# Softmax sums of an attention block: two f32 copies gathered by f32 matmuls, or added, split into f16 parts and gathered by f16 matmuls

### What does this kernel compute?

```python
mu = jnp.mean(x, axis=1, keepdims=True)            # x: (4, 256, 64, 64)
var = jnp.var(x, axis=1, keepdims=True)
x_flat = ((x - mu) * rsqrt(var + EPS)).reshape(B, C, H * W)
correlation = einsum('bcn,bcm->bnm', x_flat, x_flat)      # 4096 x 4096 per image
attn = softmax(correlation, axis=-1)
context = einsum('bcm,bnm->bcn', x_flat, attn).reshape(B, C, H, W)
s = mean(context + x, axis=(2, 3))
h = relu(s @ w1.T + b1)
cw = sigmoid(h @ w2.T + b2)
out = x + gamma * (context * cw[:, :, None, None])
```

### What does the change do?

`whole_sums` adds the two f32 copies of a block's sums on VectorE; `high_sums` makes a scaled f16 copy of the result on ScalarE; `low_sums` makes the f16 rest on VectorE. `gather_sums` then reads these two f16 parts in place of the two f32 copies: eight matmuls for a block where there were eight f32 ones. The last two tiles (`Z_LATE = 2`) are no longer added by DMA: the last gather reads their f16 high and low parts from the rings, so it has 24 f16 matmuls. There is one `z_pair` buffer, so `high_sums(i)` waits for gather i - 1. In the own stage the gathers of blocks 0 to 2 move one tile later, their `own_sums` one tile later, their spreads to the place before the context of the next tile, and `normalise_context` of blocks 0 and 1 one tile later and of block 2 behind the last context add.

```diff
+    Z_LATE = 2
     z_copy, z_prior, newest = {}, {}, {}
     for tile in by_v:
+        if tile.v >= len(by_v) - Z_LATE:
+            continue
         z_copy[tile.v] = tile.t % Z_COPIES
         z_prior[tile.v] = newest.get((tile.blk, z_copy[tile.v]))
         newest[tile.blk, z_copy[tile.v]] = tile.v
...
-        zones = sb("zones", [P, 1], F32)
+        zones = sb("zones", [P, 2], F16)
+        z_pair = sb("z_pair", [P, 2, BLK], F16)
...
-            nc.gpsimd.memset(zones[:], float(2.0 ** -ZS)).then_inc(consts, 1)
-            pool.wait_ge(consts, 5)
+            nc.gpsimd.memset(zones[:, 0:1], float(2.0 ** (Z_FIT - Z_DOWN))).then_inc(consts, 1)
+            nc.gpsimd.memset(zones[:, 1:2], float(2.0 ** -Z_DOWN)).then_inc(consts, 1)
...
-                if tile.v is not None:
+                if tile.v in z_copy:
                     add_sums(tile)
...
+            def high_sums(i):
+
+                act.wait_ge(zt_done, i + 1)
+                if i:
+                    act.wait_ge(zs_done, i)
+                nc.scalar.activation(z_pair[:, 0, :], zsum[:, 0, cols(i)], ACT.Copy, scale=float(2.0 ** -Z_FIT)
+                                     ).then_inc(zh_done, 1)
...
+                if tile.k >= OWN0 and (tile.k - OWN0 - 7) % TPB == 0 and tile.k >= OWN0 + 7:
+                    high_sums((tile.k - OWN0 - 7) // TPB)
...
+            high_sums(QB - 1)
...
+            def whole_sums(i):
+
+                for s in range(Z_COPIES):
+                    dve.wait_ge(*added(newest[i, s]))
+                nc.vector.tensor_tensor(zsum[:, 0, cols(i)], zsum[:, 0, cols(i)], zsum[:, 1, cols(i)], ALU.add
+                                        ).then_inc(zt_done, 1)
+
+            def low_sums(i):
+
+                dve.wait_ge(zh_done, i + 1)
+                nc.vector.scalar_tensor_tensor(z_pair[:, 1, :], zsum[:, 0, cols(i)], float(2.0 ** -Z_FIT), z_pair[:, 0, :],
+                                               ALU.mult, ALU.subtract).then_inc(zl_done, 1)
+
             def own_sums(i):
 
 
                 dve.wait_ge(zs_done, i + 1)
                 nc.vector.reciprocal(rz[:], ps[:, side_bank(i), 0:TPB]).then_inc(rchain, 1)
                 dve.wait_ge(rchain, 3 * i + 1)
-                nc.vector.tensor_copy(rz_pair[:, 0, :], rz[:]).then_inc(rchain, 1)
+                up = float(2.0 ** (ZS - Z_DOWN))
+                nc.vector.tensor_scalar(rz_pair[:, 0, :], rz[:], up, None, ALU.mult).then_inc(rchain, 1)
                 dve.wait_ge(rchain, 3 * i + 2)
-                nc.vector.tensor_tensor(rz_pair[:, 1, :], rz[:], rz_pair[:, 0, :], ALU.subtract).then_inc(rchain, 1)
+                nc.vector.scalar_tensor_tensor(rz_pair[:, 1, :], rz[:], up, rz_pair[:, 0, :], ALU.mult, ALU.subtract
+                                               ).then_inc(rchain, 1)
...
-                if after > TPB and after % TPB == 1 and after // TPB <= QB - 1:
+                if after >= 3 and after % TPB == 3 and after < QB * TPB - 1:
+                    whole_sums(after // TPB)
+                if after >= TPB and after % TPB == 0:
+                    low_sums(after // TPB - 1)
+                if after == QB * TPB - 4:
+                    whole_sums(QB - 1)
+                if after == QB * TPB - 2:
+                    low_sums(QB - 1)
+                if after > TPB and after % TPB == 2 and after // TPB <= QB - 1:
                     own_sums(after // TPB - 1)
                 if after == QB * TPB - 1:
                     own_sums(QB - 1)
-                if after > TPB and after % TPB == 3 and after // TPB <= QB - 1:
-                    normalise_context(after // TPB - 1)
+                if after >= 2 * TPB and after % TPB == 0:
+                    normalise_context(after // TPB - 2)
             normalise_context(QB - 1)
...
-                for s in range(Z_COPIES):
-                    pe.wait_ge(*added(newest[i, s]))
+                pe.wait_ge(zl_done, i + 1)
 
                 if i == QB - 1:
-                    pe.wait_ge(sub_done, by_v[-1].v)
+                    pe.wait_ge(el_done, by_v[-1].v + 1)
                     pe.wait_ge(copy_done, copies_by(by_v[-1]))
                 elif i:
                     pe.wait_ge(cn_done, CH * i)
                 else:
                     pe.wait_ge(gchain, 1)
                     pe.wait_ge(xsum_done, 1)
+                late = [tile.v % RING for tile in by_v[len(by_v) - Z_LATE:]] if i == QB - 1 else []
+                parts = [(z_pair[:, a, :], zones[:, 0:1]) for a in range(2)]
+                parts += [(ring[:, r, :], zones[:, 1:2]) for r in late for ring in (eh_ring, el_ring)]
                 for t in range(TPB):
-                    for s in range(Z_COPIES):
-                        last = nc.tensor.matmul(ps[:, side_bank(i), t:t + 1], zsum[:, s, i * BLK + t * P:i * BLK + (t + 1) * P],
-                                                zones[:], start=(s == 0), stop=(s == Z_COPIES - 1))
+                    for n, (part, one) in enumerate(parts):
+                        last = nc.tensor.matmul(ps[:, side_bank(i), t:t + 1], part[:, t * P:(t + 1) * P], one,
+                                                start=(n == 0), stop=(n == len(parts) - 1))
                 last.then_inc(zs_done, 1)
...
+                if after > TPB and after % TPB == 3:
+                    spread_sums(after // TPB - 1)
                 if k - LAG == TILES - 1:
                     gather_sums(QB - 1)
...
-                if after >= TPB and after % TPB == 0:
+                if after >= TPB and after % TPB == 1:
                     gather_sums(after // TPB - 1)
-                if after >= TPB and after % TPB == 2:
-                    spread_sums(after // TPB - 1)
             spread_sums(QB - 1)
```

More of the change, by code:

```diff
@@ L28 @@
 ZS = ES + 12
+Z_DOWN, Z_FIT = 12, 5
 VAR_SAFE = 1e-3
@@ L317, in attention_gate_kernel @@
         w_done = sem("w_done")
+        zt_done = sem("zt_done")
+        zh_done = sem("zh_done")
+        zl_done = sem("zl_done")
         zs_done = sem("zs_done")
@@ L398, in _ @@
             nc.gpsimd.memset(ones16[:], 1.0).then_inc(consts, 1)
-            nc.gpsimd.memset(zones[:], float(2.0 ** -ZS)).then_inc(consts, 1)
-            pool.wait_ge(consts, 5)
+            nc.gpsimd.memset(zones[:, 0:1], float(2.0 ** (Z_FIT - Z_DOWN))).then_inc(consts, 1)
+            nc.gpsimd.memset(zones[:, 1:2], float(2.0 ** -Z_DOWN)).then_inc(consts, 1)
+            pool.wait_ge(consts, 6)
             nc.gpsimd.affine_select(out=identf[:], in_=identf[:], compare_op=ALU.not_equal, fill=1.0, base=0,
@@ L444, in _ @@
         def _(act):
-            act.wait_ge(consts, 6)
+            act.wait_ge(consts, 7)
             nc.scalar.copy(identh[:], identf[:]).then_inc(par_done, 1)
@@ L634, in low_channels @@
                                         ALU.subtract).then_inc(xl_done, 1)
-            dve.wait_ge(consts, 6)
+            dve.wait_ge(consts, 7)
             for i in range(2):
@@ L999, in other_sums @@
                 last.then_inc(o_ps, 1)
-            pe.wait_ge(consts, 6)
+            pe.wait_ge(consts, 7)
             for i in range(4):
```

### Where does the old version spend its time?

One profiled execution on the slowest core, in us unless ns is written; L12 is line 12 of the kernel. 1 busy time (PEld: TensorE's weight loads), 2 busy tenths in 40 slices (PEclk: granted clock), 3 DMA queues, 4 the chain that ended last, 5 costly groups with the idle time before them and its releaser, 6 DMA issues.

```text
span 450.3 us, 7140 instructions; the slowest of 8 cores (448.9 to 450.3 us)
## 1 busy us (share of the span) xinstructions
PE 413.3 (92%) x2282; PEld 213.7 (47%) x2282; DVE 368.7 (82%) x630; ACT 294.6 (65%) x634; POOL 141.8 (31%) x153
## 2 busy tenths in 40 slices
PE   5747789999999999999999999999999999999960
PEld 0214345544444545445454545455455456756640
DVE  3974996787988989999999999999787996357755
ACT  1617778877786886878768777756767875355301
POOL 4533445222222313223122122433344454223302
PEclk9979899999999999999999999999999999889995
DMA  8502113452534344354453453776997878435504
GB/s 225 160 4 47 32 29 59 76 89 51 91 68 75 65 77 74 68 95 70 70 95 67 75 93 57 131 128 115 257 159 130 143 126 153 84 61 95 95 9 186
DMA packets 22055, 42.57 MB, mean 95 GB/s; under 512 B 3136, under 2 KB 3200, under 8 KB 22016
## 3 DMA queue, kind: packets, MB, share of 16 engines
q0 software_dynamic: 18432, 33.56, 43.5%
q1 hardware_dynamic: 3584, 8.52, 5.8%
HBM read 6.42 MB, written 2.10 MB: 19 GB/s over the span
## 4 chain that ended last, share of the span: by engine, by line
PE 68%; DVE 17%; issue 7%; ACT 5%; DMA 2%; POOL 0%; DVEq 0%; ACTq 0%; SPq 0%
PE ps L911 30%; PE ps L942 30%; DVE cacc L731 3%; PE ps L924 2%; DVE weight L751 2%; ACT e_ring L540 2%; DVE keep L619 2%; DVE t_ring L711 2%; DVE stats L591 2%; PE ps L916 2%; PE ps L962 2%; DMA store<-xt 2%; DVE xl L633 1%; ACT store L516 1%; DVE store L847 1%
## 5 line engine op out<-in xcount | busy, mean ns | idle before, releaser
L421 POOL DMA_DIRECT2D zsum<-e_ring x128 | 110.7, 883 | 276.7 <-ACT e_ring L540 248.0
L711 DVE SCALAR_TENSOR_TENSOR t_ring<-ps,shift 128x512 f32<-128x512 f32 x128 | 87.4, 685 | 46.9 <-PE ps L911 22.1
L911 PE MATMUL ps<-xh 128*128 128x512 f16 (+3 forms) x288 | 106.5, 370 | 13.3 <-ACT store L516 7.2
L536 ACT ACTIVATE eh_ring<-t_ring 128x512 f16<-128x512 f32 x128 | 80.5, 629 | 41.3 <-DVE t_ring L711 29.0
L516 ACT ACTIVATE store<-ps,nbias 128x512 f32<-128x512 f32 x128 | 86.8, 680 | 30.8 <-DVE weight L751 28.9
L911 PE MATMUL ps<-xl,xh 128*128 128x512 f16 (+3 forms) x288 | 106.5, 370 | 0.0
L911 PE MATMUL ps<-xh,xl 128*128 128x512 f16 (+3 forms) x288 | 106.3, 370 | 0.0
L942 PE MATMUL ps<-eh_ring,xTh 128*128 128x512 f16 x256 | 97.7, 382 | 0.0
L942 PE MATMUL ps<-eh_ring,xTl 128*128 128x512 f16 x256 | 97.5, 381 | 0.0
L942 PE MATMUL ps<-el_ring,xTh 128*128 128x512 f16 x256 | 97.5, 381 | 0.0
L719 DVE TENSOR_TENSOR el_ring<-e_ring,eh_ring 128x512 f16<-128x512 f32 x128 | 87.7, 686 | 11.5 <-ACT e_ring L540 10.6
(11 more groups left out here) (95 smaller groups left out, 308.2 us busy)
## 6 DMA issues: line engine op xcount, KB each, us to landing
zsum<-e_ring POOLq DMA_DIRECT2D x128, 256.0 KB, 3.3
store<-xt SPq DMA_DIRECT2D x8, 512.0 KB, 9.7
store<-xq SPq DMA_DIRECT2D x4, 512.0 KB, 8.5
out<-store SPq DMA_DIRECT2D x6, 256.0 KB, 2.3
out<-store SPq DMA_DIRECT2D x1, 512.0 KB, 3.4
w1T<-w1t SPq DMA_DIRECT2D x1, 64.0 KB, 11.7
w2T<-w2t SPq DMA_DIRECT2D x1, 64.0 KB, 11.3
b1c<-b SPq DMA_DIRECT2D x1, 0.2 KB, 10.6
```

The costliest lines, as they stand in the source:

```text
L421: nc.gpsimd.dma_start(zsum[:, z_copy[v], cols(tile.blk)], e_ring[:, v % E_SLOTS, :], accum_op=ALU.add).then_inc(z_added[v % E_SLOTS], 16)
L536: nc.scalar.activation(eh_ring[:, v % RING, :], t_ring[:, v % EXPONENTS, :], ACT.Exp).then_inc(eh_done, 1)
L711: nc.vector.scalar_tensor_tensor(t_ring[:, tile.v % EXPONENTS, :], ps[:, tile.bank, :], float(2.0 ** (-2 * XS)), shift[:, cols(tile.blk)], ...
L911: last = nc.tensor.matmul(ps[:, slot, new:], a[:, k, m:m + P], c[:, k, n:n + BLK - new], start=(k == 0 and a is xh and c is xh), stop=(k = ...
```

### How fast was the old version?

| what | value |
|---|---|
| time, median of 3 runs | 452.79 us (452.68 to 453.0) |
| profiled execution, its own time | 452.11 us |
| its span, slowest core | 450.3 us |
| busy, whole span | PE 92%, DVE 82%, ACT 65%, POOL 31% |
| busy from 408 to 418 us | PE 10.00, DVE 7.31, ACT 5.29 us |
| L962, the gathers | 64 records of f32 128x1, first at 403.4, last at 431.5 us, median 250 ns |
| L970, a spread | 8 matmuls, 0.45 us in the chain |
| L777, normalise_context | 2 passes for a block, 681 ns each |
| chain that ended last | PE 68%, DVE 17%, issue 7%, ACT 5%, DMA 2% |

### Did it help?

The edit cost 0.81% of the run time.

| | median | ratio to before, 95% interval |
|---|---|---|
| before | 452.74 us (452.32 to 453.0, 4 runs) | 1 |
| after | 456.37 us (456.24 to 456.73, 4 runs) | 1.0081, 1.0068 to 1.0094 |

Forecast was 453.8 us with a range to 455.0. The direction came out as forecast, the size did not: +3.6 us and not +1.1. All times here are of the common, fast executions; in a few others the cores of one die ran at a lower clock and the kernel took 495 to 524 us.

What follows compares the result with a forecast made beforehand. In the last stage TensorE hardly idles until the last tile, then VectorE sets the end. Chain +1.5, context 11 early -0.5, last context add wait 0.1: sum +1.1, predicting 453.8 us, range 452.2 to 455.0.

Steps and rivals of the forecast that it cites:

- TensorE sheds 5.6 us by the f16 matmuls: Last stage gathers: f32 ones cost 1.75 to 1.9 us each, f16 ones 0.2 and the last 0.6, saving 5.6 us.
- The gain of the first two gathers is lost in new waits before the spreads: TensorE stands 0.75 us before spread 0 and 1.5 before spread 1, so context 11 ends 0.5 us early, not 3.
- The chain behind context 11 grows by 1.5 us: Gather 2 waits for normalise_context(1); the last reciprocal starts 9.6 us after context 11, against 8.1 before: +1.5 us.
- The last context add waits only 0.1 us for its matmuls: At the end of the own stage, the last context add waits 0.1 us for its matmuls, bringing the sum to +1.1.

### Why the direction was right and the size was wrong

The main cause of the 3.6 us is the place of normalise_context in VectorE's program, not the new arithmetic. The PSUM bank in which the sums of block 2 are gathered is read by the normalise pass of block 1, and the change puts this pass behind the context add, a low sum and a whole sum. TensorE stood idle for 3.1 us before that gather. With the normalise passes of blocks 0 to 2 put back one tile earlier and nothing else undone the kernel took 452.18 us, 0.9993 (0.9983 to 1.0003) of before, where the change took 456.37. The forecast had this chain nearly right. What it lacked, 2.3 us on a core where both apply, is a fall of TensorE's clock and a pass that runs twice.

**TensorE sheds 5.6 us by the f16 matmuls: right.** In the chains the four gathers took 1.68, 1.68, 1.92 and 1.75 us before and 0.18, 0.34, 0.37 and 0.62 after, together 5.5 less. A gather whose consumer waits for it took more than the 0.20 us that the distance of 0.025 us gives for eight matmuls (0.34 and 0.37), as the record of the last one is 0.16 us long by itself. TensorE's busy time in the whole span fell by 1.0 us only on the slowest cores (413.3 to 412.3), as matmuls at half clock take longer; on core 2, which kept its clock, it was 409.2.

**The gain of the first two gathers is lost in new waits before the spreads: right.** TensorE had idle times of 0.65, 0.74 and 0.64 us ahead of spread 0, gather 1 and spread 1, where it had none before. Context 12 began at 423.09 us on the slowest profiled core, against 423.50 on that of before: 0.4 us early, forecast 0.5. The mean over the eight cores was 0.3 early (422.35 against 422.65). Forecast were 0.75 us before spread 0 and 1.5 before spread 1; the second was shorter because part of VectorE's delay was paid at gather 1, which waits for the normalise pass of block 0.

**The chain behind context 11 grows by 1.5 us: right mechanism, 0.36 us too small.** The terms given for it add up to 9.5 us, where the sum says 9.6. From the first matmul of context 12 to the last reciprocal it took 8.30 us before and 10.16 on cores at full clock, +1.86. The gather in it took 0.35 us and not 0.2, and the spread 0.62 and not 0.45.

**The last context add waits only 0.1 us for its matmuls: wrong on five of eight cores, and the larger part of the miss.** This step took TensorE's clock as given. In the 5 us with the long idle time TensorE was busy for 1.90 us; then the granted clock was at 0.50 (1.2 GHz) on core 6, where the same stretch had 1.00 before. Context 15 took 2.60 us there and 1.33 on core 0, which kept 2.4 GHz, and the spread 1.03 against 0.62. The last context add came 1.27 us later after the last reciprocal, and the reciprocal 0.45 later: 1.72 us together. With matmuls of no use put into the idle time, so that only the clock was changed, all eight cores stayed at full clock and the kernel took 455.21 us, 1.2 less. A program over all cores ends with its slowest core, so it is enough that some cores fall. The Trainium skill, TensorE: Matmul & The Clock Gate, section "Part 1: The HAM clock gate", says that the gate sets the rate by how busy the engine has been recently, and that its watch runs freely and does not start over with the kernel. The trace is in line with both, as cores with the same 1.90 us of work went either way.

**A pass was not in the sum at all.** The condition for low_sums is true once more after the last tile, so low_sums of block 3 runs twice, the second time between the last context add and the normalise passes that end the stage. Without it this distance was 3.69 us in place of 4.29 on all cores; the time itself fell only by 0.13 (456.24 us), within the scatter of the runs, but by 0.67 where the clock was held up as well (454.54 against 455.21). Reading the condition at its last value would have shown it before any run.

The account for a core whose clock fell, from context 12 to the last reduction: 13.40 us before, 17.48 after, +4.08. Of this 1.77 is the order of the chain (15.17 is left with the repeat and the clock taken out), 0.60 the repeated pass and 1.72 the clock; a hundredth is rounding. The forecast had 1.6 for the order and nothing for the other two. The start 0.41 us earlier leaves 3.67, and the last reductions of the two profiled executions lie 440.58 - 436.90 = 3.68 apart. Behind them the first matmuls of the gate took 0.60 us against 0.41, as the clock was at half by then, and about 0.3 more lies in the output and was not traced.

The order and the price of the clock have one root. With the normalise passes put back 13.91 us were left, 0.51 over before, of which 0.41 lies behind the last context add, where low_sums of block 3 still ran twice (3.07 us against 2.66). The clock still fell on three of eight cores by context 15, but there a normalise pass ran while the late context ended, so that the last context add was not delayed. The rest of the change then shows a gain: context 12 came 1.2 us earlier than in the kernel before, at like clock (32.15 against 33.4 us from the last of the short matmuls near 390 us, on all but one core of each; 33.1 in the changed kernel). By these distances it is 0.7 us ahead of before at the last reduction, and the median is 0.5 us lower (452.18 against 452.7), but the interval of the ratio reaches to 1.0003, so this gain is not shown by the times.

Two things stay open. Why the kernel without the repeat came no lower than 456.24 us is not known in full; its slowest profiled core was 1.48 us late before the last stage began, and the cause of that was not traced. And no run tells what the f16 sums are worth with the order restored and the repeat gone as well.

### What carries over to other kernels?

When a pass moves by one place in the program of an in-order engine, list who waits for it: here a gather on another engine waited not for its data but for the reader of its bank. Then follow each new loop condition to the last value of the loop. And when a change makes idle time on TensorE close to the end, price the matmuls behind it at half clock too, and keep something on the other engine that can cover them; normalise_context(2) ahead of the last context add did so at no cost (5.51 us from the last reciprocal to the last reduction, against 5.61 to 6.87 with it behind).

### What was not expected of the hardware?

The clock fell on some cores after idle times much shorter than 3.1 us. In the run with the passes of blocks 0 and 1 put back, TensorE idled 1.2 us before one gather and 1.5 us before the next spread, with a context of six matmuls between them, and four of eight cores still ran part or all of context 15 at 1.2 GHz (context 15 took 2.44 us on one of them). In the kernel before, where TensorE had no wait there, none did. The cores do the same work in the same distances to 0.02 us, and yet some fall and some do not, so a forecast for the slowest core has to take the fallen case.

And the clock fell where TensorE was busy all the time. From about 387 to 390 us both kernels issue 128 matmuls of one or two columns, 0.025 us apart, and towards their end or right behind it the clock fell to half on all eight cores. In the stretch from 386 to 398 us TensorE was busy for 12.00 of 12 us on every core, and the granted clock was 0.72 on six cores and 0.86 on two before the change, 0.72 on two and 0.86 on six after it. A core with 0.72 takes about 1.6 us more to context 12 (33.1 against 31.4 to 31.5 us in the changed kernel). This is one reason why cores are 2 us apart at context 12; that they reach the short matmuls at different times is another. The slowest core of both profiled executions is one with 0.72, so it is not what sets the two kernels apart.
